# A GRU's input projections between the steps of its recurrence: r and z as two pieces of 128 columns instead of one of 256

### What is the reference?

```python
def cell(h, x):
    gi = x @ W_ih + b_ih                      # 512 -> 3*512
    gh = h @ W_hh + b_hh
    i_r, i_z, i_n = jnp.split(gi, 3, axis=-1)
    h_r, h_z, h_n = jnp.split(gh, 3, axis=-1)
    r = jax.nn.sigmoid(i_r + h_r)
    z = jax.nn.sigmoid(i_z + h_z)
    n = jnp.tanh(i_n + r * h_n)
    h_new = (1.0 - z) * n + z * h
    return (h_new, h_new)

x = x + _L0_cond_ref(x, cond_2048, L0_cond_Wq, L0_cond_Wo)
x = x + _L1_cond_ref(cond_2048, x, L1_cond_W_ih, ...)   # cell, 256 times
```

### What was edited?

The r/z share of a block becomes two shares, r and z, each of four pieces of 128 columns. The slots in a block of 16 steps move from steps 0, 2, 4, 6 (r and z) and 8, 10, 12, 14 (n) to steps 0 to 3 (r), 5 to 8 (z) and 10 to 13 (n). Evacuations, which follow one step after a share's last piece, move from steps 7 and 15 to 4, 9 and 14; the bias from step 8 to 10; the transpositions of y from steps 3, 7, 11, 15 of a chunk to 4, 9, 14, 15. Ahead of step 0 there are two shares of 128 columns instead of one of 256, in two banks, and each is evacuated by itself.

```diff
-Y_AT = [KF * k + KF - 1 for k in range(KF)]
+Y_AT = [4, 9, 14, 15]
...
 def rz_shares(block):
-    return [("rz", block, 0)]
+    return [("r", block, 0), ("z", block, 0)]
...
-SLOTS = [*range(0, BLOCK // 2, 2), *range(BLOCK // 2, BLOCK, 2)]
+SLOTS = [5 * share + f for share in range(GATES) for f in range(KF)]
...
-BIAS_AT = {t + 1: SHARES[i][1] for t, i in EVACUATE_AT.items() if SHARES[i][0] == "rz"}
+BIAS_AT = {t + 1: SHARES[i][1] for t, i in EVACUATE_AT.items() if SHARES[i][0] == "z"}
...
         def add_bias(n):
-            pool.wait_ge(gi_made, shares_until("rz", n))
+            pool.wait_ge(gi_made, shares_until("z", n))
...
-            if kind == "rz":
+            if kind == "r":
                 wait(act, biased, n)
-                act.activation(gi_rows[:, 0:PAIR], summed[:, 0:PAIR], ACT.Copy)
+                act.activation(gi_rows[:, 0:PAIR], summed[:, 0:PAIR], ACT.Copy).then_inc(gi_made, 1)
+            elif kind == "z":
                 act.activation(gi_rows[:, PAIR:ROW].rearrange("p (h n) -> p h n", h=PARTS)[:, :, 0:GATE],
-                               summed[:, PAIR:2 * PAIR].rearrange("p (h n) -> p h n", h=PARTS),
+                               summed[:, 0:PAIR].rearrange("p (h n) -> p h n", h=PARTS),
                                ACT.Copy).then_inc(gi_made, 1)
...
         act.wait_ge(rows_zeroed, 3)
-        evacuate(0)
+        for i in range(PARTS):
+            evacuate(i)
...
                 for j in range(KF):
-                    cols = 2 * PAIR * j
-                    mm = pe.matmul(summed[DK * j:DK * j + DK, 0:2 * PAIR],
+                    cols = 2 * PAIR * j + (PAIR if kind == "z" else 0)
+                    mm = pe.matmul(summed[DK * j:DK * j + DK, 0:PAIR],
                                    xT[:, f, BLOCK * n:BLOCK * n + BLOCK, :].rearrange("p s b -> p (s b)"),
-                                   wih[:, f, cols:cols + 2 * PAIR], start=first, stop=last)
+                                   wih[:, f, cols:cols + PAIR], start=first, stop=last)
```

### Where does the old version spend its time?

How to read it: one execution, slowest core, us unless ns; L and a number is a source line. 1 busy time by engine, 2 the same in 40 slices (tenths; PEclk the granted TensorE clock), 3 DMA queues, 4 the chain that set the end, 5 groups by cost and what they waited for, 6 DMA issues and landing times.

```text
span 900.5 us, 58565 instructions; the slowest of 8 cores (895.1 to 900.5 us)
## 1 busy us (share of the span) xinstructions
PE 859.5 (95%) x26132; PEld 681.2 (76%) x26140; DVE 500.6 (56%) x2673; ACT 430.2 (48%) x2439; POOL 195.7 (22%) x612
## 2 busy tenths in 40 slices
PE   8898989999999999999999999999999999999997
PEld 3222368888888888888888888888888888888776
DVE  2758437555555555555555555555555555555554
ACT  1245544544454545544545445544444545444453
POOL 5277821111111121111111121111111211111111
PEclk9999999999999999999999999999999999999999
DMA  8786300000000000000000000000000000000000
GB/s 133 130 188 163 104 19 10 8 4 14 5 13 5 14 5 13 16 13 5 13 4 14 4 8 11 16 14 4 13 4 14 5 14 16 13 4 13 5 5 15
DMA packets 13919, 24.20 MB, mean 27 GB/s; under 512 B 1858, under 2 KB 10722, under 8 KB 13668
## 3 DMA queue, kind: packets, MB, share of 16 engines
q1 hardware_dynamic: 13668, 20.46, 10.2%
HBM read 9.91 MB, written 1.05 MB: 12 GB/s over the span
## 4 chain that ended last, share of the span: by engine, by line
PE 68%; DVE 12%; ACT 5%; issue 2%; ACTq 0%
PE zn_sums L982 34%; PE r_sums L982 29%; DVE turned L899 4%; DVE turned_n L904 3%; ACT z_triples L860 3%; PE gi_sum L957 3%; DVE states L918 3%; DVE turned_z L906 2%; PE gi_sum L963 1%; ACT h_triples L863 1%; PE y_turned L975 0%; ACT L844 0%; PE y_turned L963 0%; ACT y_rows L838 0%; DVE y L740 0%
## 5 line engine op out<-in xcount | busy, mean ns | idle before, releaser
L982 PE MATMUL zn_sums<-whh,states 128*2 128x128 f32 x16384 | 545.7, 273 | 0.7 <-issue 0.2
L982 PEld LDWEIGHTS zn_sums<-whh,states 128*2 128x2 f32 x16384 | 414.5, 85 | 37.1 <-DVE states L918 1.5
L982 PE MATMUL r_sums<-whh,states 128*2 128x128 f32 x8192 | 319.2, 273 | 21.7 <-DVE states L918 19.5
L982 PEld LDWEIGHTS r_sums<-whh,states 128*2 128x2 f32 x8192 | 196.6, 85 | 90.8 <-DVE states L918 81.5
L787 POOL COPY h_triples<-states 128x4 f32<-128x4 f32 x512 | 97.1, 190 | 645.3 <-DVE states L918 645.3
L899 DVE STREAM_TRANSPOSE turned<-r_sums 128x64 f32<-128x64 f32 x256 | 67.9, 265 | 250.7 <-PE r_sums L982 250.7
L855 ACT ACTIVATE r_and_gi<-turned 128x4 f32<-128x4 f32 x256 | 44.8, 175 | 278.7 <-DVE turned L899 278.7
L860 ACT ACTIVATE z_triples<-turned_z 128x4 f32<-128x4 f32 x512 | 106.3, 208 | 109.3 <-DVE turned_z L906 109.3
L918 DVE TENSOR_TENSOR_SCAN states<-z_triples,h_triples 128x12 f32<-128x12 f32 x512 | 93.8, 183 | 88.8 <-ACT h_triples L863 62.7
L904 DVE STREAM_TRANSPOSE turned_n<-zn_sums 128x64 f32<-128x64 f32 x512 | 135.8, 265 | 3.3 <-PE zn_sums L982 3.0
L906 DVE STREAM_TRANSPOSE turned_z<-zn_sums 128x64 f32<-128x64 f32 x512 | 106.6, 208 | 0.0
(11 more groups left out here) (95 smaller groups left out, 418.0 us busy)
## 6 DMA issues: line engine op xcount, KB each, us to landing
wih<-in_wih SPq DMA_DIRECT2D x4, 768.0 KB, 5.2
whh<-in_whh SPq DMA_DIRECT2D x4, 768.0 KB, 5.9
keys<-q_hi SPq DMA_DIRECT2D x12, 128.0 KB, 3.8
qrys<-q_hi SPq DMA_DIRECT2D x12, 128.0 KB, 4.0
even_seeds<-seed_rows SPq DMA_DIRECT2D x16, 96.0 KB
odd_seeds<-seed_rows SPq DMA_DIRECT2D x16, 96.0 KB
x_proj<-in_x SPq DMA_DIRECT2D x4, 256.0 KB, 3.2
keys<-q_mid SPq DMA_DIRECT2D x8, 128.0 KB, 4.4
```

The lines of the kernel that those rows point to most:

```text
L982: mm = pe.matmul(bank[DK * j:DK * j + B, 0:PAIR], states[:, t, k // PC, :, k % PC, 2], whh[:, k, j, at:at + PAIR], start=False, stop=(k == ...
```

### How long did it take before?

| what | value |
|---|---|
| time, median of 3 runs | 902.31 us (901.97 to 902.41) |
| the profiled execution's own time | 902.76 us |
| its span, slowest core | 900.5 us (cores: 895.1 to 900.5) |
| TensorE busy | 859.5 us, 95% |
| VectorE, ScalarE, GpSimd busy | 500.6 (56%), 430.2 (48%), 195.7 us (22%) |
| chain that ended last | TensorE 68%, VectorE 12%, ScalarE 5% |
| granted TensorE clock, mean | 0.996 |
| matmuls of 256 columns for r and z | 512, mean 379 ns |
| matmuls of 128 columns for n, into the same bank | 448, mean 273 ns |

### What was predicted before the run?

The prediction took the recurrence's 256 steps, each a loop through all engines, as the bound. From 902.3 us it took 5.2 (wide pieces) and 0.2, giving 896.9 us, 8 times in 10 within 895.6 to 898.8 us.

### What happened to the run time?

Run time went up by 0.52%.

| what | before | changed |
|---|---|---|
| time | 902.41 us, median of 5 (901.97 to 903.76) | 908.33 us, median of 5 (905.74 to 909.46) |
| ratio | | 1.0052 (95% interval 1.0036 to 1.0067) |
| the profiled execution's own time | 902.76 us | 909.46 us |
| its span, slowest core | 900.5 us | 907.6 us |
| its spans, all cores | 895.1 to 900.5 us | 893.8 to 907.6 us |

The account below looks back on a forecast made before the run.

Parts of the forecast that it names:

- What bounds a step: Recurrence, 256 steps: each lasts a loop through all engines; without an input piece TensorE waits 0.15 us, the step 2.96 us.
- A 128-column r or z piece is as free as one of n, a 256-column one costs 0.09 us: Projection pieces in recurrence steps: 60 wide-slot steps lose their excess, 120 narrow slots cost nothing; 5.2 us goes.
- The forecast's check: Kernel before, 464.07 to 488.12 us: eight steps exceed eight of 2.96 us by nearly 0.35 us, agreeing with the wide-piece cost.
- The opening gains 0 to 0.3 us: Before the recurrence: r half evacuated before z is summed, so the bias starts up to one 0.28 us activation earlier.
- Evacuations and transpositions of y do no harm where they are: Recurrence steps without a piece: as many evacuations and transpositions of y as before; no cost put on them.
- Extra fetched instructions may take some tenths back.: Instruction fetch: the added instructions may take back some tenths of a us of the gain.
- The strongest way to the other side: Runs of four filled steps: 120 narrow pieces each delay 0.09 us, 10.8 us against 5.2 saved, about 908 us; slower: 0.03.

### Why was the prediction wrong?

The forecast was 896.9 us, faster with 0.93; measured were 908.33 us, a ratio of 1.0052 (1.0036 to 1.0067).

The main cause of the outcome: TensorE stops in the midst of its matmuls, 313 times on the eight cores instead of 55, at two fixed stretches of every 256 of its instructions and nowhere else. On the slowest core the excess, the time that its steps take over their undisturbed length (that of the shortest of the eight cores, step by step), grew by 12.4 us, against 5.0 us that the change saves. Two thirds of the time in the stops (46 of 71 us over the eight cores) are waits for the program itself. Each of the 180 stops in the main stretch ended 1.19 to 1.67 us after a 16,384-byte packet of the instruction queue had ended. The changed kernel uses 256 instructions (a page) in 3.64 us where steps are filled. To bring the next page, counted from place 188 of one page over the next packet's start and end to 1.45 us behind it, takes 3.4 us in the median and over 3.9 us one time in ten: none of the 892 pages that took under 3.5 us has a stop in the main stretch, and 147 of the 306 that took over 3.8 us have one. The other third of the time, 133 stops around the start of a packet, goes with the same packets in place, but what ends these stops is not shown.

- **What bounds a step.** The forecast said a step is a loop through the engines, with 0.15 us in which TensorE waits for the state. That holds for undisturbed steps.
- **A 128-column r or z piece is as free as one of n, a 256-column one costs 0.09 us.** Right: filled steps last 2.95 to 2.97 us, four in a row too, and all undisturbed steps together became 5.0 us shorter in the first measurement and have the same length in two more measurements, on two chips; 5.2 us were forecast. (The forecast's check, that eight steps exceed eight of 2.96 us by nearly 0.35 us, is 0.37 us by the same rows: 24.05 less 23.68. It still agrees with four wide pieces at 0.09.)
- **The opening gains 0 to 0.3 us.** Right: the first seed came 0.29 us earlier.
- **Evacuations and transpositions of y do no harm where they are.** Borne out for a like placement: wide pieces in groups of four steps, with evacuations and y in the free steps, took 0.9999 of the time before (0.9989 to 1.0009).
- **"Extra fetched instructions may take some tenths back."** This is the step that failed. The mechanism was named, not worked out and mis-sized: put at tenths of a us, it goes with 7.9 us more on the average core (excess over the undisturbed steps 10.1 us instead of 2.2) and 12.4 us on the slowest, and the slowest sets the time. The profile before had the hint: 205 instruction packets of 256 in 900 us are one in 4.4 us on average, but within the recurrence one in 3.8 us, and the trace before already had 55 stops at the same two stretches.
- **The strongest way to the other side** was that narrow pieces pile up and cost 0.09 us each, about 908 us. The time nearly came out; the mechanism did not, as the undisturbed filled steps are free.

The Trainium skill has the fetch on "Runtime: NRT & Kernel Launch", section "Instruction fetch mechanics": blocks of 16 KiB, 256 instructions, fetched while the ones before are executed. The traces agree on the size. The section calls the cost of crossing such a boundary "mostly hidden"; by that the 896.9 us would stand. The measurement decides: here 180 of 1,624 crossings show as stops in the main stretch, and the excess of the slowest core grew by 12.4 us.

What ties the stops to the number of instructions and their crowding, beside their place: inside the changed kernel the excess of all cores falls from 5.5 us a block where r, z and n have pieces (68.9 instructions per us) to 3.1 where n has none (67.6) and 0.4 in the last block, which has no pieces (64.9); the first block, with 10.7 us, is left out. With the wide r and z pieces of the kernel before issued in halves, in groups of four steps, 103 of the 122 steps that are over 0.05 us too long stand in or right behind the first group. (With halves at their old places there were 26 stops and a ratio of 1.0021, in groups 98 and 1.0027; but that was on two chips, and the changed kernel had 118 stops on one chip and 363 on another, so the two can't be set against each other.) With pieces of n in half as many instructions, beside the changed kernel on one chip, the long steps fell from 145 to 15 where n has its slots and from 222 to 186 elsewhere; as those steps also became 0.14 us longer, this shows the density and not the count alone.

What is left open: the same changed kernel, measured twice more, had a ratio of 0.9971 (0.9961 to 0.9982) on one chip and 1.0071 (1.0044 to 1.0098) on another, with 3.5 and 11.8 us of excess at the same 752.0 us of undisturbed steps. So the sign of this change depends on how often the supply is late. The packets themselves take 1.02 to 1.03 us in all three measurements; the wait for a packet's start differs, 0.75 us where the kernel was faster than before and 0.87 and 0.90 us where it was slower, and why was not found. No run made the fetch itself faster or slower. The wide pieces in groups, the halves in place and the pieces of n as one matmul were run on a chip on which the changed kernel was not, and how many stops the kernel before has there is not known. With 73 instructions per us in its filled steps the kernel with halves in groups had 98 stops, the changed kernel with 70 on the same chip 118: a short peak is not the whole measure either.

### What carries over to other kernels?

When work is fitted into an engine's idle time, count its instructions as well as its time: a gap that the sums don't need may be the one in which the supply of instructions catches up, as it seems to be here. Look for idle time "issue" in the midst of equal instructions, count on which place of every 256 it falls, and compare the spans of cores that run the same program; a spread that grows says that a fixed cost has become one of chance. A gain of half a per cent on such a kernel should be timed on more than one chip.

### What did the runs show of the hardware?

- A packet of 16,384 bytes comes on the instruction queue for every 256 instructions of TensorE. Counted from its first instruction in the trace, from the passing of place 188 of each 256 go 0.6 to 0.9 us to the next packet's start (medians of four traces), 1.0 us for the packet (0.9 to 1.34 from the tenth to the ninetieth percentile) and 1.45 us until TensorE goes on. Some seven hundred stops at places 170 to 199, in nine traces, ended 1.19 to 1.67 us after a packet.
- At 64.9 instructions per us there are hardly any stops (0.4 us of excess over eight cores in a block), at 67.0 few (55 in an execution), and at 68.9, in stretches of 70.3, between 118 and 363 in one execution, depending on the chip.
- A piece of 128 columns costs TensorE more as fewer, wider matmuls, though its sums are the same: nothing with 32 weight columns each, 0.14 us a step with 64, 0.19 us with 128. A weight load takes 0.11, 0.14 and 0.19 us.
